# Four buffers for the experts' results, and an expert's second product made among the next one's first

## The chip, the core and the metric

The kernel runs on one core of a Trainium2 chip. The metric is the device time of one execution in microseconds (us); the profile is that of one execution. TensorE (PE) multiplies, VectorE (DVE), ScalarE (ACT) and GpSimd (POOL) work on tiles, SyncE (SP) only issues DMAs. Each engine works through its own queue in order; semaphores tie the queues together.

## The reference

A stack in three parts: half a mixture-of-experts layer, a two-layer Mamba block, and the same mixture-of-experts layer again. There are 8192 tokens of 128 numbers, 32 experts with 512 hidden units, and each token goes to its two best experts; an expert takes at most 615 of them. The change lies in the expert part, which is run twice:

```python
def _L0_ffn_ref(x, gate_w, gate_b, w1, b1, w2, b2):
    ...
    C = int(math.ceil(T * K / E * CF))
    ...
    xe = jnp.zeros((E, C, D), x.dtype).at[flat_e, pos_d].add(x_rep, mode='drop')
    he = jax.nn.gelu(jnp.einsum('ecd,edf->ecf', xe, w1) + b1[:, None, :], approximate=False)
    ye = jnp.einsum('ecf,efd->ecd', he, w2) + b2[:, None, :]
    y_flat = ye[flat_e, jnp.minimum(pos, C - 1)] * valid[:, None].astype(x.dtype)
    y = (y_flat.reshape(T, K, D) * w[..., None]).sum(axis=1)
...
x = x + 0.5 * _L0_ffn_ref(_layernorm(x, axis=-1), ...)
x = x + _L0_attn_ref(_layernorm(x, axis=-1), ...)
x = x + 0.5 * _L0_ffn_ref(_layernorm(x, axis=-1), ...)
```

## The kernel before

`build` calls `emit_moe`, `emit_attention` and `emit_moe` again, with a barrier of all engines between them. `emit_moe` has three phases. First the tokens are normalised, routed and scattered to `xe_slots`, one row per slot with the row number that its result goes to as a 129th value. Then come the experts, and last the results in `y_rows` are read back, weighted and added. Only the middle phase is changed.

It goes over 32 experts, in a loop written out for two of them (`experts`, lines 584 to 592; the first and the last two are outside the loop); `par` is the expert's parity and picks one of two buffers. The 615 slots are five pieces (`SLOTS`), four of 128 and one of 103 rows. For expert e the engines do the following.

- SP (lines 609 to 617) keeps the loads two experts ahead. It waits until `rows_out` of e is cast, and loads the tokens `xe` of e+2 in two DMAs (512 and 103 rows); it waits until the fourth H of e is made, and loads w1 of e+2; it waits until Y of e is made (`y_ready`), and loads w2 of e+2.
- TensorE (lines 636 to 655) makes the first product in four parts, H, k = 0 to 3, each of 128 hidden units for all 615 slots, into two alternating buffers; then it transposes the tokens of e+1 into XT; then it makes the second product Y, for each of the five slots four matmuls over k. XT and Y have one buffer each. H waits for the copy of XT into `xeT` (`xt_copied`) and for w1, each part k also for the GELU that frees its buffer; XT waits for `xe`; Y waits for the GELUs of e, for w2, and for DVE to have emptied Y of e-1 (`y_copied`).
- ACT (lines 662 to 668) turns each H into `hT` with bias and GELU, after Y of e-2, which used the same buffer, is made.
- DVE (lines 678 to 700) copies XT of e+1 into `xeT`, then casts the row numbers of e+1 to integers in `rows_out`, and then adds the bias to Y of e into `ye`, in two instructions (512 and 128 columns). The cast waits for `y_scattered` of e-1, since `rows_out` and `ye` have two buffers.
- POOL (lines 712 to 719) waits for `rows_out` and `ye` of e and issues five indirect DMAs that scatter the rows of `ye` to `y_rows`.

In the first of the two stages SP, ACT and DVE also prepare weights for the attention (`early`), ahead of the first expert.

Of the kernel before, what the change touches and what calls it, by code (L numbers as in the profile page):

```python
# [12 lines left out]
P = 128  # L13
# [57 lines left out]
def emit_moe(nc, f, T, E, CAP, F, x_src, mix, out_dst, ln_dst, w, scratch, consts, named_sem, packs=None):  # L71
# [25 lines left out]
    with top:  # L97
# [454 lines left out]
                        pool.wait_ge(scattered[par], 256 * (NCH // 2))  # L552


        xe_loaded = [sem("xe_loaded0"), sem("xe_loaded1")]
        xt_ready = sem("xt_ready")
        xt_copied = sem("xt_copied")
# [2 lines left out]
        y_ready = sem("y_ready")  # L560
        y_copied = sem("y_copied")
        rows_out_ready = sem("rows_out_ready")
        y_scattered = [sem("y_scattered0"), sem("y_scattered1")]

        with ExitStack() as c2:
            def sb2(name, shape, dt=F32):
# [3 lines left out]
                return c2.enter_context(nc.psum_tensor(f"{name}_{f}", shape, dt))  # L570

            xe = sb2("xe", [P, 2, NS, DW])
            rows_out = sb2("rows_out", [P, 2, NS], U32)
            xeT = sb2("xeT", [P, 2, NS * P])
            hT = sb2("hT", [P, 2, KF, CAP])
            ye = sb2("ye", [P, 2, NS, D])
            XT = pb2("XT", [P, 1024])
            H = pb2("H", [P, 2, 1024])
            Y = pb2("Y", [P, 1024])
# [3 lines left out]

            def experts(fori, step):

                for par in range(2):
                    step(par, 0, par)
                with fori(1, E // 2 - 1) as j:
                    for par in range(2):
                        step(2 * j + par, j, par)  # L590
                for par in range(2):
                    step(E - 2 + par, E // 2 - 1, par)

            def within(e, ahead):

                return not isinstance(e, int) or e + ahead < E

            with nc.Block() as block:
                @block.sync
                def _(sp):  # L600
                    def load_xe(e, par):
                        rows = xe_dram[bass.ds(e * CAP, CAP), :]
                        sp.dma_start(xe[:, par, 0:NS - 1, :],
                                     rows[0:FULL, :].rearrange("(s p) d -> p s d", p=P)
                                     ).then_inc(xe_loaded[par], 16)
                        sp.dma_start(xe[0:LAST, par, NS - 1, :], rows[FULL:CAP, :]
                                     ).then_inc(xe_loaded[par], 16)

                    def step(e, j, par):
                        if within(e, 2):  # L610

                            own_wait(sp, spare_s, rows_out_ready, e + 1)
                            load_xe(e + 2, par)
                            own_wait(sp, spare_s, h_ready, KF * e + KF)
                            load_w1(sp, e + 2, par)
                            own_wait(sp, spare_s, y_ready, e + 1)
                            load_w2(sp, e + 2, par)

                    load_xe(0, 0)
                    load_xe(1, 1)  # L620
                    if early is not None:
                        early.load(sp)
                    experts(sp.Fori, step)
                    if early is not None:
                        early.finish(sp)

                @block.tensor
                def _(pe):
                    def transposes(e, j, par):
# [6 lines left out]
                    def step(e, j, par):  # L636
# [12 lines left out]
                        pe.wait_ge(w2_loaded[par], 16 * j + 16)  # L649
                        pe.wait_ge(y_copied, e + 1)  # L650
                        for s, (at, n) in enumerate(SLOTS):
                            for k in range(KF):
                                ins = nc.tensor.matmul(Y[0:n, s * D:(s + 1) * D], hT[:, par, k, at:at + n],  # L653
                                                       w2[:, par, k, :], start=(k == 0), stop=(k == KF - 1))
                        ins.then_inc(y_ready, 1)

                    transposes(0, 0, 0)
                    experts(pe.Fori, step)

                @block.scalar  # L660
                def _(act):
                    def step(e, j, par):
# [12 lines left out]

                @block.vector
                def _(dve):
                    def copy_tokens(e, j, par):
                        dve.wait_ge(xt_ready, e + 1)
                        if not (isinstance(j, int) and j == 0):  # L680
                            dve.wait_ge(h_ready, KF * e - KF)
                        nc.vector.tensor_copy(xeT[:, par, 0:CAP], XT[:, 0:CAP]).then_inc(xt_copied, 1)  # L682
                        if not (isinstance(j, int) and j == 0):
                            dve.wait_ge(y_scattered[par], 16 * NS * j)
                        nc.vector.tensor_copy(rows_out[:, par, 0:NS - 1], xe[:, par, 0:NS - 1, D])  # L685
                        nc.vector.tensor_copy(rows_out[0:LAST, par, NS - 1:NS], xe[0:LAST, par, NS - 1:NS, D]
                                              ).then_inc(rows_out_ready, 1)

                    def step(e, j, par):
                        if within(e, 1):  # L690
                            copy_tokens(e + 1, j + par, 1 - par)
                        dve.wait_ge(y_ready, e + 1)
                        bias = b2[:, bass.ds(e, 1), :]
                        nc.vector.tensor_tensor(
                            ye[:, par, 0:NS - 1, :], Y[:, 0:FULL].rearrange("p (s d) -> p s d", d=D),
                            bias.to_broadcast([P, NS - 1, D]), ALU.add)
                        nc.vector.tensor_tensor(  # L697
                            ye[0:LAST, par, NS - 1:NS, :],
                            Y[0:LAST, FULL:FULL + D].rearrange("p (s d) -> p s d", d=D),
                            bias[0:LAST], ALU.add).then_inc(y_copied, 1)  # L700

# [7 lines left out]

                @block.gpsimd  # L710
                def _(pool):
                    def step(e, j, par):
                        own_wait(pool, spare_p, rows_out_ready, e + 1)
                        own_wait(pool, spare_p, y_copied, e + 2)
                        for s, (at, n) in enumerate(SLOTS):
                            nc.gpsimd.indirect_dma_start(  # L716
                                out=y_rows, in_=ye[0:n, par, s, :], in_offset=None,
                                out_offset=bass.IndirectOffsetOnAxis(ap=rows_out[0:n, par, s:s + 1], axis=0),
                                bounds_check=2 * T - 1, oob_is_err=False).then_inc(y_scattered[par], 16)

                    experts(pool.Fori, step)
                    for par in range(2):
                        pool.wait_ge(y_scattered[par], 16 * NS * (E // 2))


        y_loaded = [sem("y_loaded0"), sem("y_loaded1")]
# [796 lines left out]
```

## Time and profile before

| What | us |
|---|---|
| Time, median of 3 runs (3598.75 to 3601.33) | 3600.95 |
| The profiled execution | 3598.22 |
| Its span, first to last instruction | 3596.5 |
| PE busy, share of the span | 2384.9 (66%) |
| DVE busy | 2429.1 (68%) |
| POOL busy | 2264.2 (63%) |
| ACT busy | 1578.5 (44%) |
| Second product Y, L653, 2560 matmuls: busy, idle before them | 346.1, 105.0 |
| Cast of `rows_out`, L685, 64 times: busy, idle before them | 10.9, 615.4 |

Times in the rows count from the span's start. The experts run from about 251 to 655 and from about 3138 to 3534; the attention lies between. The shares over the span mix stages with different limits, so the stages are read apart. A "matmul" of the program is two of the trace's instructions here. A line of the timeline that says x40 stands for forty merged instructions; the time in brackets is how long the engine had stood idle before it, and what released it.

### The profile page before, as it was taken

Reading aid. Unit: us, or ns where it says so; the run is one execution under the profiler, and the core shown is the slowest. Engines: PE = TensorE matmul, PEld = TensorE weight load, DVE = VectorE, ACT = ScalarE, POOL = GpSimd, SP = SyncE. Lnnn points to the kernel's source line nnn. Section 1 sums busy time; section 2 is a strip of 40 time slices with the busy share of each in tenths; the row PEclk is TensorE's granted clock in tenths of the full one; section 3 lists DMA queues with packets and bytes.
Section 4 is the critical chain, followed back from the end, with each engine's and each line's share of the span. In section 5 each row is a group of like instructions: output and inputs, shape, how many; then the busy total and the mean of one; then the engine's idle time right before and its main releaser. Section 6 shows DMA issues by size and latency. Waiting matters only on the chain. (4 is left out here: it accounts for less than half of the span.)

```text
span 3596.5 us, 33686 instructions
## 1 busy us (share of the span) xinstructions
PE 2384.9 (66%) x8048; PEld 1280.7 (36%) x8048; DVE 2429.1 (68%) x3010; ACT 1578.5 (44%) x2388; POOL 2264.2 (63%) x1461
## 2 busy tenths in 40 slices
PE   2228888137787887877867778788687522288881
PEld 1216766113232332323323333233232211166661
DVE  4511111539999999999999999999999776211114
ACT  2302222246555555555565656555656233122220
POOL 4754555337777767777677676776777557544541
PEclk9999999569898998988989989889899955599996
DMA  8513333624443444444444444444444332133335
GB/s 291 163 56 86 86 83 83 176 80 141 140 144 132 153 145 138 146 136 147 141 138 148 142 140 145 132 150 145 138 148 136 119 94 77 27 90 80 85 82 148
DMA packets 402272, 452.34 MB, mean 126 GB/s; under 512 B 47588, under 2 KB 253088, under 8 KB 399968
## 3 DMA queue, kind: packets, MB, share of 16 engines
q1 hardware_dynamic: 361632, 420.75, 38.1%
q0 software_dynamic: 30720, 24.63, 2.5%
q10 hardware_dynamic: 9856, 6.29, 0.5%
q8 instruction: 18, 0.29, 0.0%
q14 instruction: 46, 0.38, 0.0%
HBM read 375.18 MB, written 88.83 MB: 129 GB/s over the span
## 5 line engine op out<-in xcount | busy, mean ns | idle before, releaser
L1315 POOL TENSOR_TENSOR Hst<-Hst,Cb 128x1024 f32<-128x1024 f32 x512 | 1201.3, 2354 | 558.1 <-DVE Hst L1257 553.8
L1408 PE MATMUL Y_a<-Hst,ident 128*128 128x512 f32 x2048 | 1092.9, 676 | 449.5 <-POOL Hst L1315 449.2
L1257 DVE TENSOR_TENSOR_SCAN Hst<-dA,DBX 128x1024 f32<-128x1024 f32 x512 | 1170.5, 2286 | 58.3 <-DVE DBX L1250 2.7
L1408 PEld LDWEIGHTS Y_a<-Hst,ident 128*128 128x128 f32 x2048 | 412.5, 212 | 1092.7 <-POOL Hst L1315 691.0
L1178 ACT ACTIVATE dA<-dt,lt 128x511 f32<-128x511 f32 x1024 | 656.4, 710 | 37.5 <-DVE Hst L1257 19.3
L716 POOL DMA_INDIRECT y_rows<-ye,rows_out x320 | 392.6, 1227 | 429.0 <-DVE ye L697 350.7
L1250 DVE TENSOR_TENSOR DBX<-DTX,Bb 128x1024 f32<-128x1024 f32 x512 | 629.1, 1229 | 19.2 <-DVE DTX L1218 0.2
L667 ACT ACTIVATE hT<-H,b 128x615 f32<-128x615 f32 x256 | 197.9, 773 | 552.2 <-PE H L643 552.2
L685 DVE CAST rows_out<-xe 128x4 uint32<-128x4 f32 x64 | 10.9, 170 | 615.4 <-DMA y_rows<-ye,rows_out 615.4
L653 PE MATMUL Y<-w,hT 128*128 128x128 f32 (+1 forms) x2560 | 346.1, 302 | 105.0 <-DVE ye L697 100.8
L653 PEld LDWEIGHTS Y<-w,hT 128*128 128x128 f32 (+1 forms) x2560 | 333.5, 212 | 118.0 <-DVE ye L697 71.3
L530 POOL DMA_INDIRECT xe_slots<-xn,sidx x256 | 258.6, 1010 | 109.6 <-issue 96.0
L643 PE MATMUL H<-xeT,w 128*128 128x512 f32 (+1 forms) x1024 | 299.8, 444 | 7.7 <-ACT hT L667 5.7
L1341 PE MATMUL HB_a<-hT_a,pk 128*128 128x512 f32 x512 | 230.1, 592 | 0.0
L643 PEld LDWEIGHTS H<-xeT,w 128*128 128x128 f32 x1024 | 167.0, 193 | 136.9 <-issue 125.8
L1108 ACT COPY xc<-HB_a 128x512 f32<-128x512 f32 x64 | 37.4, 585 | 242.5 <-PE HB_a L1341 242.5
L1341 PEld LDWEIGHTS HB_a<-hT_a,pk 128*128 128x128 f32 x512 | 97.2, 190 | 123.1 <-issue 122.6
L682 DVE COPY xeT<-XT 128x615 f32<-128x615 f32 x64 | 50.6, 791 | 120.0 <-PE XT L633 119.9
L1298 POOL TENSOR_SCALAR u<-ux 128x1024 f32<-128x1024 f32 x32 | 116.6, 3645 | 22.0 <-ACT ux L1132 22.0
L346 PE MATMUL PT<-ident,xg 128*128 128x128 f32 x128 | 31.5, 427 | 123.8 <-ACT xg L298 123.8
L633 PE MATMUL XT<-ident,xe 128*128 128x128 f32 (+1 forms) x320 | 45.3, 274 | 98.1 <-DMA xe<-xe_slots 98.1
L1142 ACT COPY dt<-HB_a 128x1024 f32<-128x1024 f32 x32 | 32.4, 1012 | 176.3 <-DVE HB_a L1211 176.3
(133 smaller groups left out, 2322.9 us busy)
## 6 DMA issues: line engine op xcount, KB each, us to landing
Bb<-bc_rows SPq DMA_DIRECT2D x512, 256.0 KB, 3.6
Cb<-bc_rows SPq DMA_DIRECT2D x512, 256.0 KB, 3.4
w<-in_w SPq DMA_DIRECT2D x128, 256.0 KB, 2.9
xe_slots<-empty SPq DMA_DIRECT2D x10, 1983.4 KB, 24.0
xe<-xe_slots SPq DMA_DIRECT2D x64, 258.0 KB
yk<-y_rows SPq DMA_DIRECT2D x32, 512.0 KB, 6.0
y_rows<-zeros SPq DMA_DIRECT2D x8, 1024.0 KB, 14.4
r_head<-r SPq DMA_DIRECT2D x32, 256.0 KB, 3.7
```

Source lines behind the costliest of these rows:

```text
L530: nc.gpsimd.indirect_dma_start(out=xe_dram, in_=xn[:, par, k, t, :], in_offset=None, out_offset=bass.IndirectOffsetOnAxis(ap=sidx[:, par, ...
L643: ins = nc.tensor.matmul(H[:, k % 2, a:b], w1[:, par, k * P:(k + 1) * P], xeT[:, par, a:b], start=True, stop=True)
L653: ins = nc.tensor.matmul(Y[0:n, s * D:(s + 1) * D], hT[:, par, k, at:at + n], w2[:, par, k, :], start=(k == 0), stop=(k == KF - 1))
L667: nc.scalar.activation(hT[:, par, k, :], H[:, k % 2, 0:CAP], ACT.Gelu, bias=b1[:, bass.ds(e * KF + k, 1)]).then_inc(g_ready, 1)
L716: nc.gpsimd.indirect_dma_start(out=y_rows, in_=ye[0:n, par, s, :], in_offset=None, out_offset=bass.IndirectOffsetOnAxis(ap=rows_out[0:n, p ...
L1178: ins = nc.scalar.activation(dA[:, n % RA, h, 1:], dt[:, h, 1:], ACT.Exp, scale=late[:, layer, a:a + 1])
L1250: v_.tensor_tensor(DBX[:], DTX[:], Bb[:, s, :].unsqueeze(1).to_broadcast([P, EH, L]), ALU.mult).then_inc(dbu, 1)
L1257: v_.tensor_tensor_scan(H[:, n % RH].rearrange("p h t -> p (h t)"), dA[:, n % RA].rearrange("p h t -> p (h t)"), DBX[:].rearrange("p h t - ...
L1298: g_.tensor_scalar(u1[:], ux[:], 1.0, -1.0, ALU.add, ALU.add).then_inc(u1_ready, 1)
L1315: g_.tensor_tensor(H[:, n % RH], H[:, n % RH], Cb[:, s, :].unsqueeze(1).to_broadcast([P, EH, L]), ALU.mult).then_inc(h_times_c, 1)
L1341: ins = mm(ps, W[:, w, o:o + P], hT[:, i:i + L], start=(i == 0), stop=(i == DC - 1))
L1408: ins = mm(Y[:, h, :], ident[:], H[:, n % RH, h, :], start=False, stop=(n == NST - 1))
```

## The change

`ye` and `rows_out` get four buffers in place of two (RO), and `y_scattered` four semaphores; the loop of all engines is written out for four experts, q being e modulo 4. `xe`, `xeT`, `hT`, w1 and w2 keep two buffers, XT and Y one. The cast of `rows_out` for expert e+1 now waits for the scatter four experts back.

On TensorE the step of e now makes the second product of e-1: slots 0 and 1 after H1, slots 2 and 3 after H2 and the transposes of e+1, slot 4 after H3. Y of the last expert follows alone. The other engines keep their order, with the condition of "first time round" rewritten for the new indices.

```diff
-        y_scattered = [sem("y_scattered0"), sem("y_scattered1")]
+        y_scattered = [sem(f"y_scattered{q}") for q in range(RO)]
...
-            rows_out = sb2("rows_out", [P, 2, NS], U32)
+            rows_out = sb2("rows_out", [P, RO, NS], U32)
...
-            ye = sb2("ye", [P, 2, NS, D])
+            ye = sb2("ye", [P, RO, NS, D])
...
+                    def results(e, jj, q, slots):
+
+                        j, par = pair(jj, q)
+                        if slots[0] == 0:
+                            pe.wait_ge(g_ready, 2 + KF * e + KF)
+                            pe.wait_ge(w2_loaded[par], 16 * j + 16)
+                            pe.wait_ge(y_copied, e + 1)
+                        for s in slots:
...
+                        if slots[-1] == NS - 1:
+                            ins.then_inc(y_ready, 1)
+
+                    BETWEEN = {1: (0, 1), 2: (2, 3), 3: (4,)}
...
                             ins.then_inc(h_ready, 1)
-                        if within(e, 1):
-                            transposes(e + 1, j + par, 1 - par)
-                        pe.wait_ge(g_ready, 2 + KF * e + KF)
-                        pe.wait_ge(w2_loaded[par], 16 * j + 16)
-                        pe.wait_ge(y_copied, e + 1)
...
-                        ins.then_inc(y_ready, 1)
+                            if k == 2 and within(e, 1):
+                                transposes(e + 1, *after(jj, q))
+                            if k in BETWEEN and not (isinstance(e, int) and e == 0):
+                                results(e - 1, *((jj, q - 1) if q else (jj - 1, RO - 1)), BETWEEN[k])
...
-                        if not (isinstance(j, int) and j == 0):
-                            dve.wait_ge(y_scattered[par], 16 * NS * j)
-                        nc.vector.tensor_copy(rows_out[:, par, 0:NS - 1], xe[:, par, 0:NS - 1, D])
...
+                        if not (isinstance(jj, int) and jj == 0):
+                            dve.wait_ge(y_scattered[q], 16 * NS * jj)
+                        nc.vector.tensor_copy(rows_out[:, q, 0:NS - 1], xe[:, par, 0:NS - 1, D])
```

TensorE in the loop, before, from the last part of H to Y (w is w1 or w2; ISA and REGISTER_ALU are waits and their register arithmetic):

```order
L643 MATMUL H<-xeT,w_0 128x512
L643 MATMUL H<-xeT,w_0 128x103
L630 ISA
L633 MATMUL XT<-ident,xe 128x128 x4
L633 MATMUL XT<-ident,xe 128x103
L648 REGISTER_ALU
L650 REGISTER_ALU
L653 MATMUL Y<-w_0,hT 128x128 x16
L653 MATMUL Y<-w_0,hT 103x128 x4
```

TensorE in the loop of the changed kernel, from XT to the first H of the next step:

```order
L645 MATMUL XT<-ident,xe 128x128 x4
L645 MATMUL XT<-ident,xe 128x103
L658 MATMUL Y<-w_0,hT 128x128 x8
L671 REGISTER_ALU
L673 MATMUL H<-xeT,w_0 128x512
L673 MATMUL H<-xeT,w_0 128x103
L658 MATMUL Y<-w_0,hT 103x128 x4
L667 REGISTER_ALU
L668 ISA
L671 ISA
```

Y has moved from behind XT to three places in the next step, and its last slot is now what stands directly ahead of the next step's waits (L668, L671).

DVE in the loop, before, with its waits:

```order
L694 ISA [waits y_ready_0]
L694 TENSOR_TENSOR ye<-Y,b_0 128x512
L697 TENSOR_TENSOR ye<-Y,b_0 103x128
L679 REGISTER_ALU
L681 ISA [waits xt_ready_0]
L682 COPY xeT<-XT 128x615 [waits h_ready_0]
L684 ISA
L685 CAST rows_out<-xe 128x4 [waits y_scattered0_0]
```

DVE in the loop of the changed kernel, at the same place:

```order
L721 ISA [waits y_ready_0]
L721 TENSOR_TENSOR ye<-Y,b_0 128x512
L724 TENSOR_TENSOR ye<-Y,b_0 103x128
L706 REGISTER_ALU
L708 ISA [waits xt_ready_0]
L709 COPY xeT<-XT 128x615 [waits h_ready_0]
L711 ISA
L712 CAST rows_out<-xe 128x4 [waits y_scattered0_0]
```

Nothing has moved on DVE: the sums still stand ahead of the copy. What has moved is when the semaphores behind the waits are set: `y_ready` of e at the end of the next step, `y_scattered` of the buffer four experts back. SP's order is unchanged as well.

## Rows read from the trace of the kernel before

**Rows 1.** Busy time by stretch: PE, PEld, DVE, ACT, POOL, then PEclk, DMA share, GB/s.
```profile
300.00:630.00 330.00, 284.25 (x1642) 225.99 (x1642) 46.69 (x135) 83.51 (x108) 165.95 (x136) 0.92 0.32 83
3180.00:3510.00 330.00, 281.81 (x1668) 223.32 (x1668) 46.69 (x135) 83.52 (x108) 167.41 (x138) 0.93 0.32 83
```

**Rows 2.** Who waited for whom, 250 to 640: us in total, times, longest us.
```profile
DVE rows_out L685 <- DMA y_rows<-ye,rows_out: 308.2, 30, 12.0
...
PE Y L653 <- DVE ye L697: 47.4, 26, 3.8
```

**Rows 3.** Timeline, all engines, 3340 to 3366: start us, us, operation [idle before <-releaser].
```profile
3348.60 0.28 DVE L697 TENSOR_TENSOR ye<-Y,b 103x128 f32<-103x128 f32 x1
...
3349.03 4.68 PE L653 MATMUL Y<-w,hT 128*128 128x128 f32 x40 [2.12 <-DVE ye L697]
...
3349.74 0.99 POOL L716 DMA_INDIRECT y_rows<-ye,rows_out  x1 [4.33 <-DVE ye L697]
...
3353.55 4.58 PE L643 MATMUL H<-xeT,w 128*128 128x512 f32 x16
...
3354.85 2.24 POOL L716 DMA_INDIRECT y_rows<-ye,rows_out  x1 [0.30 <-issue]
...
3357.97 0.69 PE L633 MATMUL XT<-ident,xe 128*128 128x128 f32 x5
...
3359.59 0.17 DVE L685 CAST rows_out<-xe 128x4 uint32<-128x4 f32 x1 [10.00 <-DMA y_rows<-ye,rows_out]
...
3359.73 0.68 DVE L694 TENSOR_TENSOR ye<-Y,b 128x512 f32<-128x512 f32 x1
...
3360.53 0.79 DVE L682 COPY xeT<-XT 128x615 f32<-128x615 f32 x1
...
3361.46 0.98 POOL L716 DMA_INDIRECT y_rows<-ye,rows_out  x1 [4.38 <-DVE ye L697]
```

**Rows 4.** Timeline of PE alone, 250 to 640.
```profile
266.33 4.71 PE L653 MATMUL Y<-w,hT 128*128 128x128 f32 x40 [0.34 <-ACT hT L667]
...
481.41 4.71 PE L653 MATMUL Y<-w,hT 128*128 128x128 f32 x40 [1.58 <-DVE ye L697]
...
602.24 6.34 PE L653 MATMUL Y<-w,hT 128*128 128x128 f32 x40 [1.84 <-DVE ye L697]
...
625.87 6.31 PE L653 MATMUL Y<-w,hT 128*128 128x128 f32 x40 [2.14 <-DVE ye L697]
```

**Rows 5.** Timeline of PE alone, 3140 to 3530.
```profile
3146.12 4.71 PE L653 MATMUL Y<-w,hT 128*128 128x128 f32 x40 [0.34 <-ACT hT L667]
...
3504.99 4.68 PE L653 MATMUL Y<-w,hT 128*128 128x128 f32 x40 [1.11 <-DVE ye L697]
```

**Rows 6.** Timeline, all engines, 244 to 275 (first expert).
```profile
271.08 0.69 DVE L694 TENSOR_TENSOR ye<-Y,b 128x512 f32<-128x512 f32 x1 [4.12 <-PE Y L653]
271.13 0.38 SPq L124 DMA_DIRECT2D w<-in_w  x1
...
272.11 0.36 SPq L606 DMA_DIRECT2D xe<-xe_slots  x1
```

**Rows 7.** Timeline, all engines, 240 to 249.5 (first load).
```profile
243.52 0.40 SPq L606 DMA_DIRECT2D xe<-xe_slots  x1
...
248.71 0.93 PEld L633 LDWEIGHTS XT<-ident,xe 128*128 128x128 f32 x5 [53.98 <-DMA xe<-xe_slots]
```

**Rows 8.** One line's instructions, L124 (the load of w2): its last row.
```profile
DMA to landing us min/median/max: 2.6/2.9/12.7
```

**Rows 9.** Busy time by stretch, columns as in rows 1, 271 to 279.
```profile
278.00:279.00 1.00, 1.00 (x11) 1.00 (x10) 0.00 (x0) 0.00 (x0) 1.00 (x1) 1.00 0.06 13
```

**Rows 10.** Timeline, all engines, 624 to 660 (last experts, first stage).
```profile
639.81 0.99 POOL L716 DMA_INDIRECT y_rows<-ye,rows_out  x1 [5.87 <-DVE ye L697]
...
647.49 0.99 POOL L716 DMA_INDIRECT y_rows<-ye,rows_out  x1 [0.30 <-issue]
```

**Rows 11.** Timeline, all engines, 3500 to 3542 (last experts, second stage).
```profile
3518.95 0.99 POOL L716 DMA_INDIRECT y_rows<-ye,rows_out  x1 [5.90 <-DVE ye L697]
```

More of the change, by code:

```diff
@@ L584, in experts, with pair, after @@
             def experts(fori, step):
[L586 to L592, printed above, removed]
+                for q in range(RO):
+                    step(q, 0, q)
+                with fori(1, E // RO - 1) as jj:
+                    for q in range(RO):
+                        step(RO * jj + q, jj, q)
+                for q in range(RO):
+                    step(E - RO + q, E // RO - 1, q)
             def within(e, ahead):
                 return not isinstance(e, int) or e + ahead < E
+            def pair(jj, q):
+                return 2 * jj + q // 2, q % 2
+            def after(jj, q):
+                return (jj, q + 1) if q + 1 < RO else (jj + 1, 0)
             with nc.Block() as block:
@@ L607, in load_xe, with step @@
                                      ).then_inc(xe_loaded[par], 16)
-                    def step(e, j, par):
+                    def step(e, jj, q):
+                        par = q % 2
                         if within(e, 2):
@@ L628, in _, with transposes @@
                 def _(pe):
-                    def transposes(e, j, par):
+                    def transposes(e, jj, q):
+                        j, par = pair(jj, q)
                         pe.wait_ge(xe_loaded[par], 32 * j + 32)
@@ L634, in transposes, with step @@
                         ins.then_inc(xt_ready, 1)
-                    def step(e, j, par):
+                    def results(e, jj, q, slots):
+                        j, par = pair(jj, q)
+                        if slots[0] == 0:
[3 more added lines that the diff above has]
+                        for s in slots:
+                            at, n = SLOTS[s]
+                            for k in range(KF):
+                                ins = nc.tensor.matmul(Y[0:n, s * D:(s + 1) * D], hT[:, par, k, at:at + n],
+                                                       w2[:, par, k, :], start=(k == 0), stop=(k == KF - 1))
+                        if slots[-1] == NS - 1:
+                            ins.then_inc(y_ready, 1)
+                    BETWEEN = {1: (0, 1), 2: (2, 3), 3: (4,)}
+                    def step(e, jj, q):
+                        j, par = pair(jj, q)
                         pe.wait_ge(xt_copied, e + 2)
@@ L645, in step @@
                             ins.then_inc(h_ready, 1)
-                        if within(e, 1):
-                            transposes(e + 1, j + par, 1 - par)
-                        pe.wait_ge(g_ready, 2 + KF * e + KF)
-                        pe.wait_ge(w2_loaded[par], 16 * j + 16)
-                        pe.wait_ge(y_copied, e + 1)
[L651 to L654, printed above, removed]
-                        ins.then_inc(y_ready, 1)
+                            if k == 2 and within(e, 1):
+                                transposes(e + 1, *after(jj, q))
+                            if k in BETWEEN and not (isinstance(e, int) and e == 0):
+                                results(e - 1, *((jj, q - 1) if q else (jj - 1, RO - 1)), BETWEEN[k])
                     transposes(0, 0, 0)
                     experts(pe.Fori, step)
+                    results(E - 1, E // RO - 1, RO - 1, tuple(range(NS)))
                 @block.scalar
                 def _(act):
-                    def step(e, j, par):
-                        if not (isinstance(j, int) and j == 0):
+                    def step(e, jj, q):
+                        par = q % 2
+                        if not (isinstance(e, int) and e < 2):
                             act.wait_ge(y_ready, e - 1)
@@ L677, in _, with copy_tokens, step @@
                 def _(dve):
-                    def copy_tokens(e, j, par):
+                    def copy_tokens(e, jj, q):
+                        par = q % 2
                         dve.wait_ge(xt_ready, e + 1)
-                        if not (isinstance(j, int) and j == 0):
+                        if not (isinstance(e, int) and e < 2):
                             dve.wait_ge(h_ready, KF * e - KF)
                         nc.vector.tensor_copy(xeT[:, par, 0:CAP], XT[:, 0:CAP]).then_inc(xt_copied, 1)
-                        if not (isinstance(j, int) and j == 0):
-                            dve.wait_ge(y_scattered[par], 16 * NS * j)
-                        nc.vector.tensor_copy(rows_out[:, par, 0:NS - 1], xe[:, par, 0:NS - 1, D])
-                        nc.vector.tensor_copy(rows_out[0:LAST, par, NS - 1:NS], xe[0:LAST, par, NS - 1:NS, D]
+                        if not (isinstance(jj, int) and jj == 0):
+                            dve.wait_ge(y_scattered[q], 16 * NS * jj)
+                        nc.vector.tensor_copy(rows_out[:, q, 0:NS - 1], xe[:, par, 0:NS - 1, D])
+                        nc.vector.tensor_copy(rows_out[0:LAST, q, NS - 1:NS], xe[0:LAST, par, NS - 1:NS, D]
                                               ).then_inc(rows_out_ready, 1)
-                    def step(e, j, par):
+                    def step(e, jj, q):
                         if within(e, 1):
-                            copy_tokens(e + 1, j + par, 1 - par)
+                            copy_tokens(e + 1, *after(jj, q))
                         dve.wait_ge(y_ready, e + 1)
@@ L711, in _, with step @@
                 def _(pool):
-                    def step(e, j, par):
+                    def step(e, jj, q):
                         own_wait(pool, spare_p, rows_out_ready, e + 1)
@@ L716, in step @@
                             nc.gpsimd.indirect_dma_start(
-                                out=y_rows, in_=ye[0:n, par, s, :], in_offset=None,
-                                out_offset=bass.IndirectOffsetOnAxis(ap=rows_out[0:n, par, s:s + 1], axis=0),
-                                bounds_check=2 * T - 1, oob_is_err=False).then_inc(y_scattered[par], 16)
+                                out=y_rows, in_=ye[0:n, q, s, :], in_offset=None,
+                                out_offset=bass.IndirectOffsetOnAxis(ap=rows_out[0:n, q, s:s + 1], axis=0),
+                                bounds_check=2 * T - 1, oob_is_err=False).then_inc(y_scattered[q], 16)
                     experts(pool.Fori, step)
-                    for par in range(2):
-                        pool.wait_ge(y_scattered[par], 16 * NS * (E // 2))
+                    for q in range(RO):
+                        pool.wait_ge(y_scattered[q], 16 * NS * (E // RO))
         y_loaded = [sem("y_loaded0"), sem("y_loaded1")]
```

6 lines of the change are left out of this document (4 added, 2 removed).

## The prediction, made before the changed kernel ran

> **What bounds the kernel now.** I read the stages first. In the two stretches in which the experts run, TensorE is busy 284.25 and 281.81 of 330 us, POOL about half, and the granted clock averages 0.92 and 0.93 [rows 1]: a mixture of TensorE's two levels, 1.2 and 2.4 GHz, so even the busiest engine is not full and not always at speed. Then who waits for whom: DVE waited 308.2 us, 30 times, for scatters of `y_rows` to land, and TensorE waited for DVE's sums `ye` [rows 2]. The timeline of one expert shows these waits as one ring [rows 3]. POOL begins a scatter at 3349.74, its fifth DMA is done at 3354.85 + 2.24 = 3357.09, DVE's cast of `rows_out` runs at 3359.59 once they have landed, then come the two sums (from 3359.73) and POOL begins the next scatter at 3361.46: 11.72 us per expert. TensorE hangs on that ring: after H (3353.55) and the transposes XT (3357.97) it stands until DVE has emptied Y. Over thirty experts the period, from one Y to another, is (625.87 - 266.33) / 30 = 11.98 us in the first stage [rows 4] and (3504.99 - 3146.12) / 30 = 11.96 in the second [rows 5]. So the bound is the scatter ring with its two buffers; TensorE is next.
>
> **The change part by part.** Call the expert e, and "a step" TensorE's work between two waits for `xeT`.
>
> Four buffers. The cast for expert e+1 now waits for the scatter of e-3 instead of e-1. A scatter with its landing and the cast takes 3359.59 - 3349.74 = 9.9 us and now has three periods: the wait is gone. The casts, sums and DMAs are as many as before. POOL alone needs 3357.09 - 3349.74 = 7.35 us and some 0.3 between DMAs, 7.7 per expert, so it isn't the next bound.
>
> TensorE's own work. The counts stay; the order becomes H0, H1, Y(e-1) slots 0 and 1, H2, XT(e+1), slots 2 and 3, H3, slot 4. At the full clock: four H 3357.97 - 3353.55 = 4.42, XT 0.69, Y 4.68 [rows 3]: 9.79 us. The ends of such rows overlap the next start (3349.03 + 4.68 is 0.16 behind 3353.55), so 9.63 is the lower bound; nothing in the trace shows a Y amid H, and 0.2 more for the switches is the upper one. I take 9.79. ACT's GELUs stay covered: H has two buffers, and between H0 and H2 now lie H1 and 1.8 us of Y.
>
> The wait that takes its place. DVE's queue keeps its order: sums of e-1, then the copy of XT into `xeT` for e+1, then the sums of e. The sums of e-1 need the last slot of Y(e-1), which is now made at the very end of step e. Queued behind them stands the copy for e+1, though its XT was ready in the middle of the step, and TensorE's next H waits for that copy. So every step ends with TensorE standing: DVE wakes 0.04 behind Y's end (266.33 + 4.71 = 271.04 [rows 4], 271.08 [rows 6]); sums and copy take 3359.73 to 3360.53 + 0.79 = 1.59 us; TensorE wakes after 0.15 (second sum done at 3348.60 + 0.28, Y at 3349.03 [rows 3]). Together 1.78 us, none of it covered. With register arithmetic ahead of the waits it may be 0.1 more; by the shorter wake twice, 1.67.
>
> Period: 9.79 + 1.78 = **11.57 us**, with bounds 9.63 + 1.67 = 11.3 and 11.8. The old gap, up to 2 us or more, is exchanged for one nearly as long; what is won is mainly the clock and the jitter.
>
> Here a rule of the Trainium skill stands against the row. "Perfetto Trace Analysis", section "Optimization Strategy", says that a gap repeating on the engine that should be saturated can mean too few buffers for the next tile. For the old gap the trace agrees (a scatter's landing, two buffers). By it more buffers would close the gap, 9.79 a step; by DVE's order they leave 11.57.
>
> SP's loads. The wait for Y(e) ahead of the load of w2 for e+2 now ends a step later, and behind it on SP's queue stand the tokens `xe` of e+3 and w1 of e+3. All three start when Y(e) is done, call it T0. XT(e+3) needs the tokens after the gap, three H and two slots: 1.78 + 3.32 + 1.81 = T0 + 6.9. When do they land? The second half of `xe` was issued 272.11 - 271.04 = 1.07 us behind T0 where the loop left SP the same sequence [rows 6]. A load of `xe` with another one queued beside it let XT begin 248.71 - 243.52 = 5.19 us after its second half was issued [rows 7]. That gives T0 + 6.3, hidden with 0.6 to spare. The other bound has w2 landing first, 2.9 us [rows 8]: 0.09 + 2.9 + 5.19 = T0 + 8.2, 1.3 late. Nearest is the stretch after 271: with w2, `xe` and then w1 issued, the DMA engines' share is down to 0.06 from 278.0 on, T0 + 7.0 [rows 9]. I take no delay, and keep 0.1 to 0.3 in the range. w1 and w2 are needed a step later still and stay hidden.
>
> **The sum.** Y(0) now ends behind H and XT of expert 1: 271.04 + 4.42 + 0.69 = 276.15. Y(30) ends 30 periods later, less the XT that the last step lacks: 276.15 + 347.1 - 0.69 = 622.56. Sums and POOL's start add 0.04 + (3361.46 - 3359.73) = 1.77, so the scatter of expert 30 starts at 624.3 instead of 639.81 [rows 10]: 15.5 us earlier. In the second stage Y(0) ended at 3146.12 + 4.71 = 3150.83; the same steps give 3504.1 instead of 3518.95 [rows 11]: 14.8 us. Behind that nothing changes: the last scatter stands directly behind this one on POOL (647.49 - 639.81 = 7.68 us [rows 10]), and Y(31), some 5.7 us after Y(30) with its sums and wakes, is there before. The profiled execution took 3598.22 us; 3598.2 - 30.3 = 3567.9. The median shown, 3600.95, is 2.7 higher, so I forecast **3569 us**. Each 0.1 us of period is worth 60 x 0.1 = 6 us; the bounds 11.3 and 11.8 give 3552 and 3582, and no gain is left at 11.57 + 30.3 / 60 = 12.07. About 0.2%, 7.2 us, is what a measurement of this kernel can tell from no change.
>
> **The rivals.**
>
> The clock falls in the new gap. Where TensorE had stood 1.84 us (602.24), Y ran 6.34 us and began at the low level; after 1.58 us (481.41) it ran 4.71 [rows 4]; after 2.12 us (3349.03) also 4.68 [rows 3]. So 1.78 us lies where both happen, and a fall costs 1.63 us. For it: 26 of the 64 Y now run over 6 us, so falls are common. Against it: most of those had stood 2 us or more, right behind transposes; the new gap lies between full products. If half of the 60 steps fell, 49 us would go: 3617, slower. It takes 19 falls to eat the gain, and 23 for a loss that can be told. Chance 0.12.
>
> The tokens come late. Its place is XT(e+3) in the middle of a step; its price is what the landing goes beyond T0 + 6.9, 60 times. It decides at T0 + 7.4; the far bound of T0 + 8.2 gives 60 x 1.3 = 78 us, 3646. For it: SP's order, in which the tokens stand behind a wait that ends a step later than before. Against it: both nearer rows. Chance of a full loss 0.09, of a part (3582 to 3591) 0.10.
> The Trainium skill ("DMA: Bandwidth & Descriptors", section "Why a DMA increments its semaphore by 16 and not by 1") speaks for this rival: a load is split over the largest number of engines up to 16 that divides its outer dimension, and the second half of `xe` has 103 rows, a prime number, so one engine would carry it all. No row here separates the two halves.
>
> The change does what it says to the full: no gap, TensorE bound at 9.79. That would be 60 x 1.78 = 107 us less, 3461. It needs the copy ahead of the sums on DVE, and the queue is in order. It is also the time by the Trainium skill's rule on repeating gaps. Chance 0.02.
>
> **How the numbers follow.** The forecast's own band, 3552 to 3582, has 0.67; partly late tokens or a few falls, still faster, 0.10; gap-free 0.02. The remaining 0.21 are the late tokens in full and the falls of the clock: 0.10 of it ends within 0.2% and 0.11 slower. So faster 0.79, same 0.10, slower 0.11. The range 3552 to 3598 leaves out the gap-free case, the slower ones and a margin.
>
> **What would show it.** In the changed kernel DVE should wait for Y and no longer for scatters, and the cast should not wait at all; a step should end with sums, copy, H in this order and a TensorE gap of 1.7 to 1.9 us; the distance from one XT to the next should be 11.3 to 11.8; Y's rows should show the long form in few steps, and the granted clock in the stretches of [rows 1] should come nearer to 1. TensorE waiting for `xe` ahead of XT would show the late tokens. I am wrong if the gap is absent, if XT waits for DMA in most steps, or if the clock falls in a third of the steps or more.

## The result and the profile after

| | before | changed |
|---|---|---|
| Time, median (lowest to highest, 6 runs each), us | 3600.32 (3598.75 to 3603.03) | 3613.16 (3608.04 to 3614.72) |
| The profiled execution, us | 3598.22 | 3608.04 |

The ratio is 1.0033, 95% interval 1.0020 to 1.0046: slower by 12.8 us, where 31 less were forecast. 3613 lies outside the range. The profiled execution is the fastest of the six, 9.8 us slower than the one profiled before.

Busy time by stretch in the changed kernel; columns and stretches are those of [rows 1].

```profile
300.00:630.00 330.00, 278.32 (x1637) 212.24 (x1638) 44.97 (x130) 82.73 (x107) 165.47 (x135) 0.94 0.32 84
3180.00:3510.00 330.00, 276.54 (x1611) 209.81 (x1612) 46.34 (x135) 81.97 (x106) 162.81 (x134) 0.93 0.31 84
```

The granted clock averages 0.94 and 0.93, as good as unchanged: it is still a mixture of 1.2 and 2.4 GHz. Next, who waited for whom from 250 to 660, as in [rows 2]: us in total, times, longest.

```profile
DVE ye L721 <- PE Y L658: 328.8, 32, 11.5
...
PE H L673 <- DVE xeT L709: 57.7, 31, 2.1
...
PE XT L645 <- DMA xe<-xe_slots: 1.4, 4, 0.6
```

The row of DVE that waited for scatters (308.2 us) has gone, and TensorE hardly waits for the sums `ye` any more. In their place DVE waits for Y and TensorE for DVE's copy of XT: 57.7 us in 31 waits, a new wait of about the size of the old one. The tokens `xe` hardly count. The end of one step in the loop, all engines, 404 to 414:

```profile
407.16 1.04 PE L658 MATMUL Y<-w,hT 128*103 128x128 f32 x8
...
408.35 0.69 DVE L721 TENSOR_TENSOR ye<-Y,b 128x512 f32<-128x512 f32 x1 [11.48 <-PE Y L658]
...
408.96 0.28 DVE L724 TENSOR_TENSOR ye<-Y,b 103x128 f32<-103x128 f32 x1
409.15 0.79 DVE L709 COPY xeT<-XT 128x615 f32<-128x615 f32 x1
...
410.08 3.26 PE L673 MATMUL H<-xeT,w 128*128 128x512 f32 x8 [1.89 <-DVE xeT L709]
```

The order is the one forecast: last slot of Y, sums, copy, next H. But the H that follows takes 3.26 us for 8 matmuls. PE alone, 250 to 660, shows that this isn't the usual length:

```profile
274.46 1.04 PE L658 MATMUL Y<-w,hT 128*103 128x128 f32 x8
277.18 2.41 PE L673 MATMUL H<-xeT,w 128*128 128x512 f32 x8 [1.69 <-DVE xeT L709]
...
385.46 2.40 PE L673 MATMUL H<-xeT,w 128*128 128x512 f32 x8 [1.87 <-DVE xeT L709]
...
396.99 3.79 PE L673 MATMUL H<-xeT,w 128*128 128x512 f32 x8 [1.99 <-DVE xeT L709]
400.57 2.29 PE L658 MATMUL Y<-w,hT 128*128 128x128 f32 x16
...
413.13 2.81 PE L658 MATMUL Y<-w,hT 128*128 128x128 f32 x16
```

The first of these steps belongs to the experts written out ahead of the loop: TensorE stood 1.69 us and H ran 2.41. In the loop it stood 1.87 to 2.2 us in nearly every step; sometimes H stays at 2.40 (385.46), and sometimes a stretch at 1.2 GHz lies across H and the Y behind it (3.79 and 2.29 at 396.99; 3.26 and 2.81 at 410.08 and 413.13). The granted clock, third number from the end, shows such a stretch, here within the H of 396.99, and the full clock after it:

```profile
398.20:399.50 1.30, 1.30 (x5) 0.78 (x4) 0.00 (x0) 0.73 (x1) 1.00 (x2) 0.50 0.83 205
402.70:407.00 4.30, 4.30 (x30) 3.34 (x29) 0.00 (x0) 0.77 (x1) 1.55 (x1) 1.00 0.05 2
```

Below, a "fall" is such a stretch. H ran over 3 us in 12 steps of the first stage and 14 of the second. From the sums of one step to those of the next, a step without a fall and without late tokens takes 11.2 to 11.4 us outside the loop (10.7 in the last, which has no XT) and 11.4 to 11.6 in it (385.46 to 396.99 is 11.5), one with a fall 13.0 to 13.3 (396.99 to 410.08 is 13.09): some 1.65 us for each, as long as the 1.63 us read from [rows 4].

The falls account for the time that was not forecast. POOL's scatter of expert 30, in both stages, which [rows 10] and [rows 11] show at 639.81 and 3518.95:

```profile
643.77 0.99 POOL L743 DMA_INDIRECT y_rows<-ye,rows_out  x1 [3.35 <-DVE ye L724]
```

```profile
3527.83 0.99 POOL L743 DMA_INDIRECT y_rows<-ye,rows_out  x1 [3.35 <-DVE ye L724]
```

That is 4.0 and 8.9 us later than before. The two must not be added as they stand: times count from the span's start, and the second stage began 1.5 us later than before, as its first transposes show (before, then changed):

```profile
3135.93 1.29 PE L633 MATMUL XT<-ident,xe 128*128 128x128 f32 x5 [44.55 <-DMA xe<-xe_slots]
3137.46 1.29 PE L645 MATMUL XT<-ident,xe 128*128 128x128 f32 x5 [44.61 <-DMA xe<-xe_slots]
```

So the second stage itself lost 7.3 us, and both together 11.3. Against the forecast (624.3, and 3504.1 with the same 1.5 added) they are 19.5 and 22.2 late, together 41.7; and 26 falls of 1.65 us are 42.9. Between the stages 2.4 us came back, for which no run shows a reason.

### The profile page after: what moved, and what is told of

Read it like the earlier page. It is cut to its first block and busy times, and to the rows that moved or that the text cites. A ratio compares the mean times of both kernels' runs of the same rounds, so it can differ in the third digit from the quotient of the medians.

```text
span 3606.3 us, 33220 instructions
## 1 busy us (share of the span) xinstructions
PE 2371.7 (66%) x8048; PEld 1254.4 (35%) x8048; DVE 2427.9 (67%) x3010; ACT 1577.3 (44%) x2388; POOL 2263.4 (63%) x1461
## 5 line engine op out<-in xcount | busy, mean ns | idle before, releaser
L1435 PE MATMUL Y_a<-Hst,ident 128*128 128x512 f32 x2048 | 1081.9, 670 | 453.5 <-POOL Hst L1342 453.1
L1277 DVE TENSOR_TENSOR DBX<-DTX,Bb 128x1024 f32<-128x1024 f32 x512 | 629.0, 1229 | 19.5 <-DVE Hst L1284 0.5
L721 DVE TENSOR_TENSOR ye<-Y,b 128x512 f32<-128x512 f32 x64 | 44.3, 692 | 660.3 <-PE Y L658 660.3
L673 PE MATMUL H<-xeT,w 128*128 128x512 f32 (+1 forms) x1024 | 350.6, 482 | 122.9 <-DVE xeT L709 116.1
L658 PE MATMUL Y<-w,hT 128*128 128x128 f32 (+1 forms) x2560 | 327.8, 281 | 2.1 <-DVE ye L724 2.1
L658 PEld LDWEIGHTS Y<-w,hT 128*128 128x128 f32 (+1 forms) x2560 | 308.8, 194 | 2.5 <-issue 2.5
L673 PEld LDWEIGHTS H<-xeT,w 128*128 128x128 f32 x1024 | 187.2, 210 | 279.3 <-issue 246.3
```

The source lines that it names most:

```text
L1277: v_.tensor_tensor(DBX[:], DTX[:], Bb[:, s, :].unsqueeze(1).to_broadcast([P, EH, L]), ALU.mult).then_inc(dbu, 1)
L1435: ins = mm(Y[:, h, :], ident[:], H[:, n % RH, h, :], start=False, stop=(n == NST - 1))
```

## The experiments

Theory after the result: the four buffers do what they should; making Y among the next step's products puts its end behind everything else of the step, DVE's queue (sums, then copy) makes TensorE stand there, and in the loop it stands just long enough for the clock to fall in 26 of the 60 steps. Rivals: the products' new order is itself dear, the tokens come late, or POOL or DVE is the bound. "Steps" below are the 60 from the sums of expert 0 to those of expert 30 in both stages; times are medians, ratios are to the kernel before in the same set of runs.

**Each part alone.** Four buffers, with Y again behind its own step's transposes:

```diff
-                            if k == 2 and within(e, 1):
-                                transposes(e + 1, *after(jj, q))
-                            if k in BETWEEN and not (isinstance(e, int) and e == 0):
-                                results(e - 1, *((jj, q - 1) if q else (jj - 1, RO - 1)), BETWEEN[k])
+                        if within(e, 1):
+                            transposes(e + 1, *after(jj, q))
+                        results(e, jj, q, tuple(range(NS)))
```

> Four buffers alone: the changed kernel with the second product put back behind the transposes of its own step. Theory (the scatter wait was all of the old gap, and the new gap and its falls of the clock come from the interleaving alone): no ring through POOL, a period of about 10.1 us as for the first experts of the kernel before (266.33 to 276.24 to 286.41 to 296.49), no falls of the clock, and 3598 - 126 = 3472 us. Rival (the interleaving is what wins and something else, the loads or POOL, holds a period near 11.5 whatever the order): about 3565 us. Rival (without the scatter wait nothing changes, another wait of the same length takes its place): about 3600 us.

Measured: 3476.11 us, ratio 0.9653 (0.9637 to 0.9669), as the theory had it. Busy time by stretch, columns as above, and PE alone, 395 to 420:

```profile
300.00:570.00 270.00, 258.28 (x1622) 199.49 (x1621) 48.73 (x133) 83.51 (x108) 162.96 (x134) 1.00 0.38 101
```

```profile
408.18 4.71 PE L658 MATMUL Y<-w,hT 128*128 128x128 f32 x40 [0.42 <-ACT hT L689]
412.72 4.67 PE L671 MATMUL H<-xeT,w 128*128 128x512 f32 x16
```

TensorE is busy 258 of 270 us at the full clock; what is left is 0.42 us a step in which Y waits for the last GELU. So the first part alone is worth 125 us, and the second, put on top of it, costs 137.

The interleaving alone, with two buffers (RO is also the number of experts in the loop's body, which is then two again):

```diff
-        RO = 4
+        RO = 2
...
-                return 2 * jj + q // 2, q % 2
+                return RO // 2 * jj + q // 2, q % 2
```

> The interleaving alone: the changed kernel with two buffers for the results and rows, as before. Theory (the ring through POOL is back, 11.7 us, and the new gap lies on top where the clock falls: a step takes the longer of 11.7 and 13.1): period 12.3 to 12.6, 3615 to 3635 us, slower than the changed kernel. Rival (the ring hides the gap and keeps TensorE waiting as before): about 3600 us.

Measured: 3648.01, ratio 1.0130 (1.0113 to 1.0147), above the expected range. Who waited for whom, and PE alone, 250 to 680:

```profile
DVE rows_out L712 <- DMA y_rows<-ye,rows_out: 314.2, 30, 12.3
```

```profile
432.58 2.40 PE L673 MATMUL H<-xeT,w 128*128 128x512 f32 x8 [1.98 <-DVE xeT L709]
445.46 4.09 PE L673 MATMUL H<-xeT,w 128*128 128x512 f32 x8 [3.34 <-DVE xeT L709]
```

The ring of [rows 3] is back. After some of the steps without a fall the scatter has not landed yet when Y is made, TensorE stands longer (3.34 here, 4.30 at most), and a fall follows: 39 of the 60 steps have one. I had taken the two delays as alternatives; they feed one another.

**The gap.** Six products of 128x128x128 behind the last slot of Y, into unused columns of H that nobody reads, fill most of it:

```diff
                             ins.then_inc(y_ready, 1)
+                            if not (isinstance(e, int) and e == E - 1):
+                                pe.wait_ge(g_ready, KF * e + KF + 5)
+                                for _ in range(6):
+                                    nc.tensor.matmul(H[:, 0, 640:768], ident[:], ident[:], start=True, stop=True)
```

> The changed kernel with six further 128x128x128 products behind the last slot of each Y; they write an unused part of H and nobody reads them. They fill 1.4 us of TensorE's gap and leave DVE's sums and copy, and so the length of the step, as they are. Theory (the clock falls because TensorE stands some 1.9 us at a stretch; 26 falls of 1.62 us in the two stages): falls nearly gone, period 11.3 to 11.6, and 3613 - 42 = 3571 us. Rival (late tokens and the wider gap made the loss, the clock is beside the point): 3610 us or more. Rival (falls come from the load of the chip, not from standing): as many falls as before, 3613 us.

Measured: 3569.53, ratio 0.9916 (0.9900 to 0.9933). PE alone, 395 to 412:

```profile
401.27 1.50 PE L665 MATMUL H<-ident 128*128 128x128 f32 x12
403.32 2.40 PE L677 MATMUL H<-xeT,w 128*128 128x512 f32 x8 [0.55 <-DVE xeT L713]
```

Busy time by stretch, columns as above:

```profile
300.00:570.00 270.00, 253.57 (x1685) 203.44 (x1684) 39.81 (x115) 71.69 (x93) 142.09 (x117) 1.00 0.34 89
3180.00:3450.00 270.00, 253.96 (x1699) 204.37 (x1698) 39.69 (x115) 72.01 (x93) 143.37 (x117) 1.00 0.33 87
```

No step falls, and the granted clock is 1.00 in both stretches. The next H still waits for DVE's copy, so the step is no shorter than an undisturbed one of the changed kernel; yet 44 us come back. This shows that the falls, not the gap itself, turned the forecast gain into a loss. The same with transposes in place of the products:

```diff
-                                    nc.tensor.matmul(H[:, 0, 640:768], ident[:], ident[:], start=True, stop=True)
+                                    nc.tensor.transpose(H[:, 0, 640:768], ident[:], ident[:])
```

> As filler6, but the six operations that fill the gap are transposes of the same size in place of products; nobody reads them. If transposes hold the clock as products do: no falls, 3570 us. If they don't: as many falls as in the changed kernel, 3608 to 3615 us. With the Trainium skill (TensorE: Matmul & The Clock Gate, Part 4: PE-mode transpose), which says that a transpose does not count as busy the same way, it would be the second.

Measured: 3569.44 in a single run, no falls, granted clock 1.00. PE alone, 395 to 412:

```profile
401.55 1.04 PE L658 MATMUL Y<-w,hT 128*103 128x128 f32 x8
...
402.43 0.82 PE L665 MATMUL H<-ident 128*128 128x128 f32 x6
404.48 2.40 PE L677 MATMUL H<-xeT,w 128*128 128x512 f32 x8 [1.23 <-DVE xeT L713]
```

From Y's end at 402.59 to the next H at 404.48 it is 1.89 us, of which TensorE stands the last 1.23; with transposes in that stretch the clock holds as it does with products.

**The loop.** Why did a gap forecast as 1.78 come out as 1.69 outside the loop and 1.87 to 2.2 inside? With all 32 experts written out every wait is one on a constant:

```diff
-                for q in range(RO):
-                    step(q, 0, q)
-                with fori(1, E // RO - 1) as jj:
-                    for q in range(RO):
-                        step(RO * jj + q, jj, q)
-                for q in range(RO):
-                    step(E - RO + q, E // RO - 1, q)
+                for e in range(E):
+                    step(e, e // RO, e % RO)
```

> The changed kernel with all 32 experts written out, so that every wait is against a constant and no register arithmetic stands between DVE's wake, the copy and TensorE's wake. Theory (register arithmetic makes the gap 1.87 to 2.0 in the loop where it is 1.69 outside it, and the clock falls only at the longer one): gap 1.69 everywhere, few falls, period 11.25 to 11.4, 3613 - 42 - 10 = 3561 us. Rival (position in the stage, not the length of the gap, decides the falls): gap 1.69 and as many falls, 3603 us. Rival (late tokens): XT waits for xe as before. Loading the longer code could cost some us in each stage.

Measured: 3552.97, ratio 0.9867 (0.9851 to 0.9884). Who waited for whom, 250 to 600:

```profile
PE H L668 <- DVE xeT L704: 49.9, 30, 1.7
```

Every gap is 1.69, no step falls, and most steps take 11.23 us. Is it the length of the gap, or something else that the loop brings? Written out, the copy of XT was cut into two, three and five instructions to make the gap longer:

```diff
-                        nc.vector.tensor_copy(xeT[:, par, 0:CAP], XT[:, 0:CAP]).then_inc(xt_copied, 1)
+                        CUTS = (0, 128, 256, 384, 512, CAP)
+                        for a, b in zip(CUTS, CUTS[1:]):
+                            ins = nc.vector.tensor_copy(xeT[:, par, a:b], XT[:, a:b])
+                        ins.then_inc(xt_copied, 1)
```

> The 32 experts written out, and DVE's copy of XT into xeT in two instructions (512 and 103 columns) in place of one. The copy of 615 columns took 0.79 us, the sum of 512 columns 0.69 and the one of 128 columns 0.28, so a second instruction costs some 0.17 us: the gap at the end of a step goes from 1.69 to about 1.86. Theory (the length of the gap decides whether the granted clock falls, and the loop mattered only because its register arithmetic makes the gap 1.87 or more): falls come back, 5 to 20 of 60 at this border; 3553 + 60 x 0.17 = 3563 without them, 3572 to 3596 with them. Rival (it is the loop itself, not the length of the gap): no falls, 3560 to 3566.

> As unrolled, with the copy of XT in three instructions (256, 256 and 103 columns): gap about 2.0 us. Theory (length of the gap): 20 to 35 falls of 60 at some 1.65 us each, 3573 + 33 to 58 = 3606 to 3631. Rival (the loop itself): no falls, about 3573.

> As unrolled, with the copy of XT in five instructions (four of 128 columns, one of 103): gap about 2.35 us. Theory (length of the gap): falls in half of the steps or more, 3594 + 50 to 90 = 3644 to 3684. Rival (the loop itself): no falls, about 3594.

Measured: 3556.35 (ratio 0.9875, 0.9859 to 0.9890), 3559.51 (0.9889, 0.9874 to 0.9904) and 3635.23 (1.0094, 1.0079 to 1.0109). A further piece cost only 0.06 us, so the gaps came out shorter than I had worked out: 1.75, 1.81 and 1.94. PE alone, with three pieces (395 to 420), and with five (400 to 460):

```profile
403.71 2.41 PE L668 MATMUL H<-xeT,w 128*128 128x512 f32 x8 [1.81 <-DVE xeT L706]
```

```profile
404.80 2.41 PE L668 MATMUL H<-xeT,w 128*128 128x512 f32 x8 [1.94 <-DVE xeT L706]
...
416.28 4.09 PE L668 MATMUL H<-xeT,w 128*128 128x512 f32 x8 [1.94 <-DVE xeT L706]
...
429.45 3.66 PE L668 MATMUL H<-xeT,w 128*128 128x512 f32 x8 [1.94 <-DVE xeT L706]
...
442.60 3.18 PE L668 MATMUL H<-xeT,w 128*128 128x512 f32 x8 [1.94 <-DVE xeT L706]
...
455.74 2.41 PE L668 MATMUL H<-xeT,w 128*128 128x512 f32 x8 [1.94 <-DVE xeT L706]
```

At 1.75 and 1.81 none of 60 steps falls; at 1.94, with no loop in the program, 42 do, in runs of two or three with one free step between. The times that the theory gave missed in all three, since the gaps stayed short of what was meant. So the first two kernels don't reach the gaps for which it forecast falls. The third does, and more than half of its steps fall. The question is answered: falls come without a loop once the gap is as long as the loop makes it. From three pieces to five, 0.13 us more of gap in each step cost 76 us.

**The cure.** The gap itself comes from DVE's order. With the copy of XT ahead of the sums:

```diff
-                        if within(e, 1):
-                            copy_tokens(e + 1, *after(jj, q))
+                        if within(e, 2):
+                            copy_tokens(e + 2, *after(*after(jj, q)))
...
+                    copy_tokens(1, 0, 1)
```

> The changed kernel with DVE's copy of XT put ahead of the sums of the expert before, so that TensorE's next H need not wait for the sums. Theory (the gap is DVE's order, and behind it the tokens, which SP loads only when Y of e is done, are next): no gap at the end of a step, but XT in its middle waits for xe until about 7 us after Y; period 7.0 + 4.5 = 11.5 us, 3570 us, or up to 3610 if TensorE's standing there lets the clock fall. Rival (the gap is the only bound): period 9.8, 3465 us.

Measured: 3587.84 (3570.43 to 3606.33, 9 runs), ratio 0.9968 (0.9946 to 0.9990), within what the theory allowed. PE alone, 395 to 420:

```profile
407.48 0.75 PE L645 MATMUL XT<-ident,xe 128*128 128x128 f32 x5 [2.46 <-DMA xe<-xe_slots]
408.06 3.49 PE L658 MATMUL Y<-w,hT 128*128 128x128 f32 x16
```

The gap ahead of H has gone. As a step is now shorter, the tokens are late instead: from 250 to 600 XT waited 53.5 us for `xe`, and the stretch behind the wait is at the low clock again. One wait had hidden the other. SP alone, which loads the tokens a step earlier when it waits for Y one expert further back:

```diff
-                            own_wait(sp, spare_s, y_ready, e + 1)
-                            load_w2(sp, e + 2, par)
+                        if within(e, 1) and not (isinstance(e, int) and e == 0):
+                            own_wait(sp, spare_s, y_ready, e)
+                            load_w2(sp, e + 1, 1 - par)
```

> The changed kernel with SP's order turned: the tokens and w1 of e+2 are loaded as soon as their buffers are free, and the wait for Y of e-1 with the load of w2 of e+1 comes behind them. Theory (late tokens cost only some 5 us in the two stages, since in the changed kernel XT waits 0.2 to 0.8 us for xe in about ten steps; the gap and its falls of the clock stay): XT always 6.75 to 7.0 us behind the sums' start where the clock holds, still 24 to 30 falls, 3605 to 3612 us. Rival (late tokens are what makes the gap's neighbours slow, and bring the clock down): under 3590 us.

Measured: 3616.52, ratio 1.0045 (1.0029 to 1.0062), above the expected range. XT is never late now, yet 33 steps fall rather than 26, and nothing is won: in the changed kernel late tokens were not the cause. I didn't expect more falls; my guess, which no run tests, is that a late XT now and then breaks a run of them. Both turns together:

> Both turns at once: DVE copies XT ahead of the sums, SP loads tokens and w1 ahead of its wait for Y. Theory (the gap is DVE's order, the tokens are the next bound, and nothing else holds the step until TensorE's own 9.7 us): period 9.6 to 9.8, no falls, 3440 to 3465 us, faster than four buffers alone (3476), where TensorE stands 0.4 us for the fourth GELU. Rival (POOL's 7.7 us, w2 now loaded a step later, or Y waiting for DVE's sums holds it): period above 10.1, 3480 us or more.

Measured: 3431.24, ratio 0.9528 (0.9512 to 0.9544), faster than the theory's 3440 to 3465. Busy time by stretch, and PE alone, 395 to 416:

```profile
300.00:550.00 250.00, 250.00 (x1644) 198.38 (x1643) 51.35 (x135) 83.03 (x109) 165.31 (x135) 1.00 0.45 109
```

```profile
396.07 2.31 PE L674 MATMUL H<-xeT,w 128*128 128x512 f32 x8
398.21 1.97 PE L659 MATMUL Y<-w,hT 128*128 128x128 f32 x16
400.02 1.23 PE L674 MATMUL H<-xeT,w 128*128 128x512 f32 x4
401.08 0.69 PE L646 MATMUL XT<-ident,xe 128*128 128x128 f32 x5
401.61 1.97 PE L659 MATMUL Y<-w,hT 128*128 128x128 f32 x16
403.42 1.23 PE L674 MATMUL H<-xeT,w 128*128 128x512 f32 x4
404.48 1.04 PE L659 MATMUL Y<-w,hT 128*103 128x128 f32 x8
405.35 2.31 PE L674 MATMUL H<-xeT,w 128*128 128x512 f32 x8
```

TensorE is busy all of the 250 us, no row has an idle time, and a step takes 405.35 - 396.07 = 9.28 us. This beats both kernels, and four buffers alone by 45 us: the interleaving is good once DVE and SP follow it. Written out as well:

> Copy ahead of the sums on DVE, tokens ahead on SP, and the 32 experts written out. In both_first, with the loop, a step had no gap and lasted 9.28 us, TensorE's own work, so register arithmetic lies beside work: theory, 3425 to 3435, as both_first (3431). Rival: the arithmetic of TensorE's own waits is still paid in each step, 0.1 to 0.2 us, and 3420 to 3425 follows.

Measured: 3431.12, ratio 0.9528 (0.9515 to 0.9541), the same. What the loop adds to a wait decided the sign of the change; where no engine stands waiting it costs nothing that can be measured.

## Why the prediction was wrong

**What bounds the kernel**: right, and too short. The ring was the bound, and four buffers took it away. But I compared the change with the ring only. The sentence that names TensorE as next was the place to price four buffers alone from [rows 3]: some 10 us a step, and 125 us measured. Against that the second part could be seen as a loss.

**The wait that takes its place**: right in kind. Sums, copy and H stand in this order at every step's end, and TensorE stands with them.

**TensorE's own work**, forecast at 9.79 (not under 9.63), is 9.28 us in the rows of both_first. XT and Y were taken as bars, whose ends overlap the next start; from start to start XT takes 0.53 instead of 0.69, Y 4.49 instead of 4.68 and the four H 4.26 instead of 4.42, the last for a reason that no run shows. The 0.2 that I kept for switches had the wrong sign. In the changed kernel a step took 11.23 us ahead of the loop, with the 1.69 gap, and some 11.4 to 11.6 in it. Averaged without the falls the steps of the changed kernel take (366.5 + 368.8 - 42.9) / 60 = 11.54 us (the first two are the times from the sums of expert 0 to those of expert 30, both stages; the few late tokens are in it). So the period was right by luck, by a term too large and one too small.

**The gap** is the term too small, and the step that failed. DVE's wake of 0.04 came from the first expert [rows 4 and 6], outside the loop, where the wait is one on a constant. In the loop the sum's line has an instruction of register arithmetic as well, once in each of the loop's 48 steps:

```profile
L721 DVEq FUSED_REGOPS  x48: 57/57/64, 321.7 to 3492.7; - x48
```

It takes 57 ns, and the written-out kernel has none. In the loop DVE wakes 408.35 - (407.16 + 1.04) = 0.15 behind Y, and TensorE 410.08 - (409.15 + 0.79) = 0.14 behind the copy, 0.25 in every other step. So the gap is 1.88 or 1.99, not 1.78; I had named the arithmetic as 0.1 "more" and priced only its length. With about the gap that I forecast (1.75 and 1.81, in the written-out kernels) no step falls and the time is 3556 to 3560, below the forecast of 3569; with the loop's it is 3613. In the 46 steps that have it, the 0.1 to 0.2 us cost 5 to 10 us as length (an estimate), and 26 of them lost 43 by the clock, for which the sum had nothing.

**The rival of the clock** is what happened, at the price given: 26 falls against "half of the 60 steps", 1.65 us against 1.63, and 3613 against the 3617 worked out for it. The chance of 0.12 was the mistake, and with 26 of 60 the prediction's own sign of being wrong, a third of the steps, has come. My reason against it, that the gap lies between full products and not behind transposes, was not one that a row had shown; the gaps behind which the clock fell lie between products. The trace before held the answer better than my argument: no Y that had stood 1.58 us or less ran long, and of the 18 that had stood 1.84 to 2.2 us 13 did. The 0.1 more for the arithmetic, which the prediction named, takes the gap from below that region into it.

**The late tokens**: small, as forecast (TensorE waited 1.4 us for them in each stage; by the steps of tokens_first without falls, 11.44 us against 11.54, an estimate of all that they cost is 6 us). The Trainium skill's rule on prime row counts ("DMA: Bandwidth & Descriptors", section "Why a DMA increments its semaphore by 16 and not by 1") spoke for this rival, whose far bound was 3646; the tokens were not so late, and no run shows the halves of `xe` apart. That they would matter once the gap goes (copy_first) I had not seen.

**The change does it to the full** was named with its condition, the copy ahead of the sums. The condition was not enough (3588); with SP's turn it was more than enough (3431 against 3461, by the smaller own work).

## What to carry to other kernels

Where a change has two parts, price each alone against the bound that the other leaves: one was worth 125 us here, and the other hid it. When a step is moved later, follow each in-order queue that waits for it, and move what stands behind that wait too (DVE's copy, SP's loads). A wake-up read outside the loop did not hold inside it here; read it where the step runs. And where TensorE's gap lies near one after which its clock was seen to fall, the forecast is two times with a chance for each, not one.

## What the runs showed of the hardware

In these kernels the border is sharp. With the same work around it, gaps of 1.69, 1.75 and 1.81 us in every step left the clock at 2.4 GHz in all of 180 steps; 1.94 brought it down to 1.2 GHz in 42 of 60. In the changed kernel none of the 14 steps with gaps of 1.68 to 1.80 fell, and 26 of the 46 with 1.87 to 2.23 did. What spares a step above the border, no run shows. Each fall cost some 1.65 us wherever its stretch lay; within a run of falls it lies later in each step (H of 4.09, 3.66, 3.18, then 2.41 us).

Transposes in the gap held the clock as products did (3569.44 and 3569.53, no falls). The Trainium skill ("TensorE: Matmul & The Clock Gate", section "Part 4: PE-mode transpose") says that a transpose doesn't count as busy for the clock gate as a matmul does; for this stream of float32 transposes between products the runs show no difference.

A wait on a register's value in the loop cost the waking engine 0.1 to 0.2 us more than one on a constant (DVE 0.15 against 0.04; the gap 1.88 or 1.99 against 1.69), and nothing where the engine didn't stand there (3431.24 and 3431.12).
